# A decoder kernel on eight cores: projections of the first layer in pairs of token tiles, and a reordered normalisation, gate and slice between the linear attention and the last feed-forward layer

### What does this kernel compute?

```python
x = _layernorm(x + _L0_attn_ref(x, Wqkv, Wout))            # rotary attention
x = _layernorm(x + _L0_xattn_ref(x, ctx, Wq, bq, Wk, bk))  # mixing
x = _layernorm(x + _L0_ffn_ref(x, gate_up, down))          # packed weights
x = _layernorm(x + _L1_attn_ref(x, ...))                   # linear attention
x = _layernorm(x + _L1_xattn_ref(ctx, x, ...))             # scan, gate
x = _layernorm(x + _L1_ffn_ref(x, w_gate, w_up, w_down))   # feed-forward
...
# first sublayer, x is (4, 512, 512)
qkv = (x @ Wqkv.T).reshape(batch, seq_len, 3, H, D)
q = q * cos + rotate_half(q) * sin
k = k * cos + rotate_half(k) * sin
...
# fourth sublayer
phi_q, phi_k = elu(q) + 1.0, elu(k) + 1.0
kv_sum = jnp.cumsum(phi_k * v, axis=1)
out = (phi_q * kv_sum * SCALE) @ Wo.T + bo
...
# fifth sublayer: y comes from the scan over the context, z is x
y = y * silu(z)
...
# sixth sublayer
out = (silu(x @ w_gate.T) * (x @ w_up.T)) @ w_down.T
```

### Which lines change?

First layer: the first loads come in another order, with the query weights behind input tile 0 in four pieces and the other weights in two. TensorE turns input tile 0 alone, projects its queries, turns tile 1 in the middle of that product, and then works through the order in `SEQUENCE`: queries, keys and values of tiles 0 and 1 in pairs, then tiles 2 and 3 one after the other. Tiles 2 and 3 are turned behind the values of tile 0. GpSimd's wait for the late bias moves behind the rotations of tiles 0 and 1. Linear layer: the first product multiplies by the high part of the input before it waits for the low part; the output projection is done in another order, and its last tile takes its residual through a matmul with the identity. Normalisation and gate: GpSimd also makes the shift of the norm, and ScalarE computes the gate from the unnormalised sums with scale and bias, and writes the normalised tiles too, which VectorE did before. The three parts of the first low weights of the feed-forward layer, one of them on VectorE before, are all made by GpSimd, at three places; the layer begins when two of them are there, and its first block multiplies by the high part first.

```diff
--- before.py
+++ after.py
@@ -159,6 +159,14 @@
                             ALU.pow).then_inc(k.norm_rstd[s], 1)
 
 
+def norm_shift(k, pool, layer, i):
+
+    s = i % 2
+    pool.wait_ge(k.norm_rstd[s], norm_count(layer, i) + 1)
+    k.nc.gpsimd.tensor_scalar(k.shift[:, s:s + 1], k.mean_var[:, s, 0:1], k.rstd[:, s:s + 1], -1.0, ALU.mult,
+                              ALU.mult).then_inc(k.norm_shift_ok, 1)
+
...
 
+SEQUENCE = [(tt, part) for part in range(3) for tt in range(2)] + [(tt, part) for tt in (2, 3) for part in range(3)]
+
+
 def first_plan(k):
-    order = [(("xT0", f), f) for f in range(NE)]
...
-    for tt in range(NT):
-        for part in range(3):
-            if tt > 0 and part < 2:
-                order += [(("turn", tt - 1, part, g), 4 + g) for g in range(GROUPS)]
-            order += MIXING_BEHIND.get((tt, part), [])
+    order = [(("xT0", 0), 3), (("xT0", 1), 2)]
+    for i, what in enumerate(SEQUENCE):
+        order.append((("qkv", *what), i % 4))
+        if what == (0, 2):
+            order += [(("xT0", 2), 2), (("xT0", 3), 3)]
+        if what in TURNED_BEHIND:
+            order += [(("turn", *TURNED_BEHIND[what], g), 4 + g) for g in range(GROUPS)]
+        order += MIXING_BEHIND.get(what, [])
     for n in range(-LEAD, LAST_STEP + 1):
         if n in TURN_AT:
             order += [(("turn", NT - 1, TURN_AT[n], g), 4 + g) for g in range(GROUPS)]
...
-                 (2, 0): [(("E", 2), 4)], (2, 1): [(("E", 3), 5)],
+MIXING_BEHIND = {(0, 2): [("mq", 4)], (1, 2): [("mk", 5)], (2, 0): [(("E", 0), 6)], (2, 1): [(("E", 1), 7)],
+                 (2, 2): [(("E", 2), 4)], (3, 0): [(("E", 3), 5)],
                  (3, 1): [(("aT", 0), 4), (("aT", 1), 5)], (3, 2): [(("aT", 2), 6), (("aT", 3), 7)]}
+TURNED_BEHIND = {(0, 1): (0, 0), (0, 2): (0, 1), (2, 0): (1, 0), (2, 1): (1, 1), (3, 0): (2, 0), (3, 1): (2, 1)}
 
 
 def first_loads(k, sp):
     d = k.d
     sp.dma_start(k.ident[:], d["ident"]).then_inc(k.ident_in, 16)
-    for tt in range(NT):
+
+    def tokens(tt):
         sp.dma_start(k.x[:, tt, :], d["x"][tt, :, :]).then_inc(k.x_in[tt], 16)
-    for part in range(3):
+
+    def weights(part):
         cols = slice(part * E, (part + 1) * E)
-        sp.dma_start(k.r_raw[:, :, cols], d["wqkv"][:, :, cols]).then_inc(k.r_w_in[part], 16)
+        loads = k.r_w_in[part]
+        rows = NE // len(loads)
+        for i, loaded in enumerate(loads):
+            which = slice(i * rows, (i + 1) * rows)
+            sp.dma_start(k.r_raw[:, which, cols], d["wqkv"][:, which, cols]).then_inc(loaded, 16)
+
+    tokens(0)
+    weights(0)
+    tokens(1)
     sp.dma_start(k.rope[:], d["rope"]).then_inc(k.rope_in, 16)
+    weights(1)
+    weights(2)
     sp.dma_start(k.m_w[:], d["m_w"]).then_inc(k.m_w_in, 16)
     sp.dma_start(k.m_bias[:], d["m_bias"]).then_inc(k.m_w_in, 16)
     sp.dma_start(k.m_ctx[:], d["m_ctx"]).then_inc(k.m_ctx_in, 16)
+    tokens(2)
+    tokens(3)
     sp.dma_start(k.summed[:, 0, 0:P], d["mask"]).then_inc(k.mask_in, 16)
     sp.dma_start(k.f_shift[:], d["f_shift"]).then_inc(k.f_shift_in, 16)
     sp.dma_start(k.flags[:], d["flags"]).then_inc(k.flags_in, 16)
@@ -428,16 +456,13 @@
     nc, plan = k.nc, k.r_plan
 
 
-    pe.wait_ge(k.ident_in, 16)
-    for f in range(NE):
-        plan.wait_free(pe, ("xT0", f))
-    for tt in range(NT):
-        pe.wait_ge(k.x_in[tt], 16)
+    def turn_input(tile):
+        tag = ("xT0", tile)
+        plan.wait_free(pe, tag)
+        pe.wait_ge(k.x_in[tile], 16)
         for f in range(NE):
-            done = nc.tensor.transpose(plan.psum(("xT0", f))[:, tt * P:(tt + 1) * P], k.x[:, tt, f * P:(f + 1) * P],
-                                       k.ident[:])
-            if tt == NT - 1:
-                plan.filled(done, ("xT0", f))
+            done = nc.tensor.transpose(plan.psum(tag)[:, f * P:(f + 1) * P], k.x[:, tile, f * P:(f + 1) * P], k.ident[:])
+        plan.filled(done, tag)
...
         if (tt, part) == (0, 2):
             mixing_input(0, "mq")
-        elif (tt, part) == (1, 0):
+            turn_input(2)
+            turn_input(3)
+        elif (tt, part) == (1, 2):
             mixing_input(1, "mk")
-        elif tt == 1:
-            energy(part - 1)
-        elif tt == 2 and part < 2:
-            energy(2 + part)
-        elif tt == 3 and part > 0:
+        elif tt == 2:
+            energy(part)
@@ -498,37 +525,40 @@
 
         tag = ("qkv", 0, 0)
         plan.wait_free(pe, tag)
+        pe.wait_ge(k.r_xh_ok, 1)
         for c in range(NE):
-            pe.wait_ge(k.r_xh_ok, c + 1)
-            pe.wait_ge(k.r_wq_hi_ok, c + 1)
+            pe.wait_ge(k.r_w_hi_ok, c + 1)
             nc.tensor.matmul(plan.psum(tag), k.r_xh[:, c, 0:P], k.r_w_hi[:, c, 0:E], start=c == 0, stop=False)
+        turn_input(1)
+        plan.wait_released(pe, ("xT0", 0))
         for c in range(NE):
-            plan.wait_released(pe, ("xT0", c))
             nc.tensor.matmul(plan.psum(tag), k.r_xl[:, c, 0:P], k.r_w_hi[:, c, 0:E], start=False, stop=False)
         for c in range(NE):
-            pe.wait_ge(k.r_wq_lo_ok, c + 1)
+            pe.wait_ge(k.r_w_lo_ok, c + 1)
             done = nc.tensor.matmul(plan.psum(tag), k.r_xh[:, c, 0:P], k.r_w_lo[:, c, 0:E], start=False,
                                     stop=c == NE - 1)
         plan.filled(done, tag)
 
-    lows = (k.r_wq_lo_ok, k.r_wk_lo_ok, k.r_wv_lo_ok)
-    for tt in range(NT):
-        for part in range(3):
-            if tt == 0 and part == 0:
-                first_product()
-                continue
-            tag = ("qkv", tt, part)
-            plan.wait_free(pe, tag)
-            for c in range(NE):
-                if tt == 0:
-                    pe.wait_ge(lows[part], c + 1)
-                rows, cols = slice(tt * P, (tt + 1) * P), slice(part * E, (part + 1) * E)
-                done = split_matmul(nc, plan.psum(tag), k.r_xh[:, c, rows], k.r_xl[:, c, rows], k.r_w_hi[:, c, cols],
-                                    k.r_w_lo[:, c, cols], c == 0, c == NE - 1)
-            plan.filled(done, tag)
-            if tt > 0 and part < 2:
-                turn_heads(tt - 1, part)
-            behind(tt, part)
+    pe.wait_ge(k.ident_in, 16)
+    turn_input(0)
+    for tt, part in SEQUENCE:
+        if (tt, part) == (0, 0):
+            first_product()
+            continue
+        if part == 0:
+            plan.wait_released(pe, ("xT0", tt))
+        tag = ("qkv", tt, part)
+        plan.wait_free(pe, tag)
+        for c in range(NE):
+            if tt == 0:
+                pe.wait_ge(k.r_w_lo_ok, part * NE + c + 1)
+            rows, cols = slice(tt * P, (tt + 1) * P), slice(part * E, (part + 1) * E)
+            done = split_matmul(nc, plan.psum(tag), k.r_xh[:, c, rows], k.r_xl[:, c, rows], k.r_w_hi[:, c, cols],
+                                k.r_w_lo[:, c, cols], c == 0, c == NE - 1)
+        plan.filled(done, tag)
+        if (tt, part) in TURNED_BEHIND:
+            turn_heads(*TURNED_BEHIND[tt, part])
+        behind(tt, part)
 
     def wait_turned(tt):
 
...
+
+    def input_high(tile):
+        plan.wait_full(act, ("xT0", tile))
+        nc.scalar.copy(of_tile(k.r_xh, tile), by_feature(plan.psum(("xT0", tile)))).then_inc(k.r_xh_ok, 1)
+
     def mixing_biased(part, tag):
         plan.wait_full(act, tag)
         plan.released(nc.scalar.activation(k.m_qk[:, part, :], plan.psum(tag), ACT.Identity,
                                            bias=k.m_bias[:, part:part + 1]), tag)
-
-    weight_high(0, k.r_wq_hi_ok)
@@ -733,28 +761,35 @@
         plan.wait_full(act, ("aT", f))
         plan.released(nc.scalar.copy(k.m_aT[:, f, :], plan.psum(("aT", f))), ("aT", f))
 
+    input_high(0)
+    weight_high(0)
+    input_high(1)
+    weight_high(1)
     stack_high(0, 0)
+    weight_high(2)
+    turned_heads(0, 0)
+    stack_high(1, 0)
     stack_high(0, 1)
     values(0)
+    turned_heads(0, 1)
     act.wait_ge(k.m_w_in, 32)
     mixing_biased(0, "mq")
-    turned_heads(0, 0)
+    input_high(2)
+    input_high(3)
+    stack_high(1, 1)
+    values(1)
     mixing_biased(1, "mk")
-    stack_high(1, 0)
-    turned_heads(0, 1)
-    stack_high(1, 1)
-    exponential_of_energy(0)
-    values(1)
-    exponential_of_energy(1)
     turned_heads(1, 0)
     stack_high(2, 0)
-    exponential_of_energy(2)
+    exponential_of_energy(0)
     turned_heads(1, 1)
     stack_high(2, 1)
-    exponential_of_energy(3)
+    exponential_of_energy(1)
     values(2)
+    exponential_of_energy(2)
     turned_heads(2, 0)
     stack_high(3, 0)
+    exponential_of_energy(3)
     turned_heads(2, 1)
     stack_high(3, 1)
...
-                                              ALU.subtract), ("xT0", f))
-    weight_low(0, k.r_wq_hi_ok, k.r_wq_lo_ok)
-    weight_low(1, k.r_wk_hi_ok, k.r_wk_lo_ok)
-    weight_low(2, k.r_wv_hi_ok, k.r_wv_lo_ok)
+                                    ALU.subtract).then_inc(k.r_w_lo_ok, 1)
+
+    def input_low(tile):
+        dve.wait_ge(k.r_xh_ok, tile + 1)
```

(259 more changed lines are left out.)

45 lines of the change are left out of this document (25 added, 20 removed).

### Where does the old version spend its time?

One profiled execution on the slowest core, in us unless ns is written; L12 is line 12 of the kernel. 1 busy time (PEld: TensorE's weight loads), 2 busy tenths in 40 slices (PEclk: granted clock), 3 DMA queues, 4 the chain that ended last, 5 costly groups with the idle time before them and its releaser, 6 DMA issues.

```text
span 468.4 us, 6987 instructions; the slowest of 8 cores (457.8 to 468.4 us)
## 1 busy us (share of the span) xinstructions
PE 435.9 (93%) x2142; PEld 288.9 (62%) x2142; DVE 345.7 (74%) x490; ACT 241.2 (51%) x356; POOL 171.0 (37%) x148
## 2 busy tenths in 40 slices
PE   3899999999999999899999999989998779999995
PEld 2667798665654445644444444449884349999994
DVE  1835749898893789899999999986959865343434
ACT  2554454663472458789788876421655233335410
POOL 2042331433550125035466556566994500000000
PEclk9999999999999999999999999998999978888887
DMA  7800008331161001000045000000235303335201
GB/s 203 257 1 1 1 3 218 123 92 46 42 181 23 1 29 38 1 0 1 2 113 180 1 0 1 0 0 1 91 94 177 134 1 136 135 134 186 85 1 45
DMA packets 10036, 32.57 MB, mean 70 GB/s; under 512 B 1888, under 2 KB 2400, under 8 KB 8720
## 3 DMA queue, kind: packets, MB, share of 16 engines
q1 hardware_dynamic: 10000, 32.12, 22.1%
HBM read 31.59 MB, written 0.52 MB: 69 GB/s over the span
## 4 chain that ended last, share of the span: by engine, by line
PE 54%; DVE 23%; issue 12%; POOL 3%; ACT 3%; SPq 2%; DMA 2%; DVEq 1%; POOLq 0%; ACTq 0%
PE psum L110 9%; PE psum L111 9%; PE psum L112 9%; PE psum L1305 4%; PE psum L607 4%; DVE s_state L1513 4%; DVE s_decay L1493 4%; PE psum L550 3%; PE psum L641 3%; PE psum L494 3%; PE psum L562 2%; DMA l_bias<-in_l_bias 2%; DVE s_state L1500 2%; PE psum L646 2%; DVE moments L134 2%
## 5 line engine op out<-in xcount | busy, mean ns | idle before, releaser
L1289 PE MATMUL psum<-f_xT,f_w 128*128 128x512 f32 (+2 forms) x208 | 78.9, 533 | 0.7 <-ACT f_xT L1380 0.7
L1289 PEld LDWEIGHTS psum<-f_xT,f_w 128*128 128x128 f32 x208 | 36.2, 190 | 37.8 <-issue 37.4
L1660 POOL TENSOR_TENSOR s_decay<-s_decay,s_u 128x1024 f32<-128x1024 f32 x16 | 34.9, 2181 | 46.5 <-DVE s_state L1513 26.5
L158 POOL TENSOR_TENSOR rstd<-var_eps,minus_half 128x1 f32<-128x1 f32 x20 | 13.9, 696 | 100.8 <-DVE var_eps L141 99.5
L1449 ACT ACTIVATE s_decay<-s_dt,s_a 128x512 f32<-128x512 f32 x60 | 38.3, 711 | 9.6 <-DVE s_state L1513 9.5
L1668 POOL TENSOR_TENSOR s_y<-s_y,s_state 128x1024 f32<-128x1024 f32 x16 | 39.2, 2450 | 1.7 <-DVE x L166 1.2
L1305 PE MATMUL psum<-f_down,f_hT 128*128 128x512 f32 x88 | 39.6, 598 | 0.0
L110 PE MATMUL psum<-w_xl,w_hi 128*128 128x256 f32 x128 | 39.2, 306 | 0.3 <-issue 0.3
L1513 DVE TENSOR_TENSOR_SCAN s_state<-s_decay,s_state 128x1028 f32<-128x1028 f32 x16 | 38.7, 2417 | 1.0
L111 PE MATMUL psum<-w_xh,w_lo 128*128 128x256 f32 x128 | 38.7, 302 | 0.0
L112 PE MATMUL psum<-w_xh,w_hi 128*128 128x256 f32 x128 | 38.7, 302 | 0.0
(11 more groups left out here) (223 smaller groups left out, 1045.5 us busy)
## 6 DMA issues: line engine op xcount, KB each, us to landing
w_raw<-in_w_chunks SPq DMA_DIRECT2D x8, 1536.0 KB, 7.7
f_scales<-in_f_scales SPq DMA_DIRECT2D x17, 256.0 KB, 3.6
r_raw<-in_wqkv SPq DMA_DIRECT2D x3, 1024.0 KB, 11.1
l_raw<-in_l_w SPq DMA_DIRECT2D x4, 768.0 KB, 10.6
f_words<-in_f_words SPq DMA_DIRECT2D x4, 512.0 KB, 9.5
x<-in_x SPq DMA_DIRECT2D x4, 256.0 KB, 4.7
r_wo<-in_wout SPq DMA_DIRECT2D x1, 1024.0 KB, 11.3
l_wo<-in_l_wo SPq DMA_DIRECT2D x1, 1024.0 KB, 5.3
```

What stands on the lines that cost most here:

```text
L1289: done = nc.tensor.matmul(plan.psum((what, t))[:, tokens], k.f_w[:, col:col + P], k.f_xT[:, c, tokens], start=c == 0, stop=c == NE - 1)
L1660: k.nc.gpsimd.tensor_tensor(before, before, k.s_u[:, :, 0:BEFORE], ALU.mult).then_inc(k.s_weighed_ok, 1)
```

### How long did it take before?

| what | value |
|---|---|
| time, median of 3 runs | 468.02 us (466.82 to 474.68) |
| time of the profiled execution | 470.08 us |
| span of the profiled execution, slowest core | 468.4 us (cores: 457.8 to 468.4) |
| TensorE busy, matmuls | 435.9 us, 93% |
| TensorE busy, weight loads | 288.9 us, 62% |
| VectorE busy | 345.7 us, 74% |
| ScalarE busy | 241.2 us, 51% |
| GpSimd busy | 171.0 us, 37% |
| TensorE busy in 0 to 10 us | 3.78 us, granted clock 1.00 |
| TensorE busy in 10 to 20 us | 7.27 us, granted clock 1.00 |
| TensorE busy in 350 to 360 us | 8.57 us, granted clock 1.00 |
| TensorE busy in 370 to 380 us | 5.75 us, granted clock 0.83 |
| TensorE busy in 380 to 390 us | 7.75 us, granted clock 0.83 |
| TensorE busy in 400 to 430 us | 30.00 us, granted clock 0.81 |

### Did it help?

Run time went up by 0.69%.

The changed kernel takes 470.84 us (median) against 467.76 us before, a ratio of 1.0069 with a 95% interval of 1.0043 to 1.0095. It is slower, and 5.3 us above the upper end of the range. Such cores took 457.8 to 461.0 us before.

A forecast was written before the change was run, and what follows sets the result against it. TensorE was taken to bound the first layer once it has weights and the feed-forward layer, with a VectorE chain in norm and gate. Gains 2 + 0.7 + 5 + 0.3 = 8 us gave 460 us, range 455 to 465.5.

The forecast's parts named there:

- The first layer: First layer on TensorE: first product 5.6 us earlier, 3.2 us of it lost to input transposes, about 2 us gained.
- later waits: First layer: waits for weights and rotations should be small, as GpSimd no longer waits for the late bias; no size given.
- The linear head: Linear layer's start: high parts first hide most of TensorE's 2.2 us idle; 0.7 us counted, GpSimd and VectorE nearly as busy.
- The norm and gate: VectorE's chain after the linear layer: less work, moments start near 373 instead of 378.66 us; 5 us counted.
- this contention: Before the norm and gate: a GpSimd low-weight part runs beside VectorE's last context products; no separate size given.
- The feed-forward entry: Start of the feed-forward layer: multiplying by the high part first gives 0.3 us.
- The feed-forward layer at 0.81: Feed-forward layer: bound by TensorE at a granted clock of 0.81, taken as unchanged.
- The way to the other side: Next weights load some 11 us later, plus first-layer pairs stalling on VectorE's weights and rotations; together 470 us.

The follow-up runs named there:

- the late parts: Only the linear, gate and feed-forward entry parts of the change, put in the kernel before with its first layer kept; 462.3 us, ratio 0.9971.

### Why was the prediction wrong?

**The main cause, shown.** The kernel got slower because VectorE, in the new order of the first layer, makes the four weights of the mixing attention only behind the rotation of the last keys. TensorE transposes them behind that same projection, and so waits 3.2 us. It is then busy only 1.2 of 4 us, its granted clock falls to 0.50, and most of the next projection runs at 0.43 us a matmul instead of 0.23. In the new place two of the four weightings also run beside GpSimd and take 1.51 and 1.22 us instead of 0.49. That the place of this one group of operations is the cause was shown both ways. With the weights made early in the changed kernel, in VectorE's idle time, the first layer ended at 69.4 to 70.6 us instead of 74.2 to 76.7, and the ratio to the kernel before went to 0.9964 (0.9946 to 0.9981). With the weights made late in the kernel before and nothing else touched, the first layer ended at 75.6 to 76.8 us instead of 69.6 to 70.2, and cores with a mean granted clock of 0.97 or more took some 6 us more. The changed kernel itself measured 1.0069 (1.0043 to 1.0095) and, on another chip, 1.0111 (1.0079 to 1.0144).

**The first layer: forecast 2 us gained, measured 5.6 us lost.** The prediction reckoned that the first product starts 5.6 us earlier, that 3.2 us of this go to transposes, and that later waits are small. The start was about right (8.1 us on the slowest core, forecast 7.5). The step that failed is the last: it looked at waits for weights and rotations alone, put every other wait at nothing, and did not follow the other work whose place in VectorE's order had moved with the pairs. With the first layer's part alone the kernel took 469.3 us against 463.7.

The other terms were mis-sized too. The first product ended 1.7 us earlier (16.5 instead of 18.2 us, medians of the cores), not 5.6 less one transposed tile, as the weights came in pieces of which TensorE waited for three (2.9 us on the slowest core). The transposes of the last two tiles then took 0.8 us of TensorE's time, where 2.2 were reckoned. And the waits for weights and rotations in the paired order were small but not nothing: 1.9 us for turned heads and low weights, against 0.9 us in the kernel before (core 0). Those three add up to about nothing, and nothing is what was measured with the wait for the mixing weights removed. The changed kernel then took 461.5 to 462.5 us, and the late parts without the new first layer 461.9 to 463.0 us, on one chip. So the pairs and the new order of the loads neither win nor lose anything that these runs can show.

**The linear head: forecast 0.7 us, measured between nothing and 0.9 us.** High parts first cut TensorE's wait from 2.2 to 0.8 us, and its stretch up to the first linear product became 1.4 us shorter. As the prediction had warned, the engines behind it set the limit: VectorE's chain came 0.9 us earlier than on three cores of the kernel before and no earlier than on the five others.

**The norm and gate: forecast 5 us, measured about 0.5 us.** On the core compared the chain itself gained 1.7 us and the stretch behind it 0.4, and a held scan in front of it lost 1.6. The last gate activation did come earlier with these parts alone, at 371.2 instead of 374.4 us on core 0, where 4.3 us were forecast. But the prediction allowed 2.5 us from there to the moments of the turned tile (370.5 to 373). It had been 3.9 us on the slowest core of the kernel before (374.80 to 378.66), and became 6.4 us on core 0 with these parts (371.20 to 377.60). GpSimd's second low-weight part held the mix of the own tokens for 2.81 us instead of 0.75, while TensorE waited 3.0 us. The first part had held a scan among VectorE's last contexts for 2.26 us that takes 0.69 us alone. The prediction named this contention for the contexts only, not for the mix, and left its price in a sum of 5 us without working it out; that is the mis-sized term. With the second part moved away from the mix, the mix took 0.75 us and the moments started 3.8 instead of 5.8 us behind the end of the last gate activation, though what this is worth in the whole time was not settled. The linear, gate and feed-forward parts together gave 1.3 us (ratio 0.9971, 0.9959 to 0.9983), where 6 were forecast.

**The feed-forward entry: forecast 0.3 us, measured nothing.** The first block began 0.9 us earlier, but at half the clock: its products came 0.21 us apart until the clock rose, then 0.12, and from its first to its last product the layer took 70.1 us instead of 69.1 on the cores compared.

**The feed-forward layer at 0.81, taken as unchanged.** It did not stay. The slowest core before ran it at 0.81 (77.2 us), the slowest core of the changed kernel at 1.00 from 410 us on (71.1 us). That hid a part of the loss and does not explain it: on the chip where the slowest cores of both kernels had a mean granted clock of about 0.95, the changed kernel took 476.2 us and the kernel before 471.1.

**The way to the other side.** The prediction gave 470 us for stalls of the first layer on VectorE together with a late load of the next weights. The engine was right, but neither mechanism was: the stall was for the mixing weights, not for projection weights or rotations, and the load, issued 17 us later, made TensorE wait for nothing. That 470 us came so near to the measured 470.84 is luck.
